# Attention scores of two heads on the two halves of TensorE's rows, wide and narrow key blocks in turn

## What was changed

The keys are copied as they come, head 0 on partitions 0 to 63 and head 1 on 64 to 127, and each score matmul contracts over its own 64 rows, the two heads' matmuls one after the other in the program. A turn has 8 visits of two heads in the order 0, 4, 1, 5, 2, 6, 3, 7. Wide blocks (0 to 3) use the PSUM pairs 0 and 1, one for each head; narrow blocks (4 to 7) share pair 3, one bank for each head, and their sign and zero test are taken for both heads in one instruction. Visit v waits until VectorE has passed both heads of visit v - 2. VectorE alone copies the keys, and most zero tests are no longer behind the wait for the exponential.

```diff
+ORDER = (0, 4, 1, 5, 2, 6, 3, 7)
+WIDE = SB // 2
+UNSIGNED = 7
+QUERY_AT, QUERY_TAKEN_AT, KEY_AT, KEY_TAKEN_AT = (0, 1), 4, (3, 4), 11
+def score_slot(i, h):
+    return (h, 0) if i < WIDE else (3, h * 512)
...
# ScalarE
-                nc.scalar.copy(kz[D:P, odd, 1, :], pair[2][D:P, :]).then_inc(k_taken[1], 1)
+                        act.wait_ge(masked_ready, it * BLOCKS + n - 3 + (i >= WIDE) + SCORE_CREDIT)
+                        if i < WIDE:
+                            k, c = score_slot(i, h)
+                            nc.scalar.activation(sign[:, n % MASK_SLOTS, 0:w], pair[k][:, c:c + w], ACT.Sign
+                                                 ).then_inc(signs_ready, 1)
+                        else:
+                            nc.scalar.activation(sign[:, n % MASK_SLOTS:n % MASK_SLOTS + 2, 0:w],
+                                                 pair[3][:, :].rearrange("p (h c) -> p h c", h=2)[:, :, 0:w], ACT.Sign
+                                                 ).then_inc(signs_ready, 1)
...
# VectorE
-                nc.vector.tensor_copy(kz[0:D, odd, 0, :], pair[2][0:D, :]).then_inc(k_taken[0], 1)
+                nc.vector.tensor_copy(kT[:, odd, :], pair[2][:, :]).then_inc(k_taken, 1)
-                        dve.wait_ge(exp_done, at + 1)
+                        if b == 0 and n in (0, 1, 2):
+                            dve.wait_ge(exp_done, at + (1, 1, 2)[n])
+                        if i < WIDE:
+                            dve.wait_ge(signs_ready, it * SIGNS + signs_before(v, h) + 1)
+                            nc.vector.tensor_scalar(sign[:, slot, 0:w], sign[:, slot, 0:w], 0.0, BIG, ALU.is_equal, ALU.mult)
+                        elif h == 0 and i != UNSIGNED:
+                            dve.wait_ge(signs_ready, it * SIGNS + signs_before(v) + 1)
+                            nc.vector.tensor_scalar(sign[:, slot:slot + 2, 0:w], sign[:, slot:slot + 2, 0:w], 0.0, BIG,
+                                                    ALU.is_equal, ALU.mult)
+                        if n >= MASK_SLOTS or b > 0:
+                            dve.wait_ge(exp_done, at + 1)
...
# TensorE
-                        pe.wait_ge(masked_ready, it * BLOCKS + slot_before(n) + 1 + SCORE_CREDIT)
-                            last = nc.tensor.matmul(pair[k][:, c + at:c + at + m], kz[:, odd, h, i * P:(i + 1) * P],
-                                                    qT[:, odd, i * P + at:i * P + at + m],
-                                                    start=True, stop=(at > 0))
-                            if at == 0:
-                                last = nc.tensor.matmul(pair[k][:, c:c + P], ident_b[:, :], triangle[:, :],
-                                                        start=False, stop=True)
+                        pe.wait_ge(masked_ready, it * BLOCKS + 2 * (v - 2) + 2 + SCORE_CREDIT)
                         for at in range(0, w, 512):
                             m = min(512, w - at)
+                            for h in range(2):
+                                k, c = score_slot(i, h)
+                                last = nc.tensor.matmul(pair[k][:, c + at:c + at + m],
+                                                        kT[h * D:(h + 1) * D, odd, i * P:(i + 1) * P],
+                                                        qT[h * D:(h + 1) * D, odd, i * P + at:i * P + at + m],
+                                                        start=True, stop=(at > 0))
+                        for h in range(2):
+                            k, c = score_slot(i, h)
+                            last = nc.tensor.matmul(pair[k][:, c:c + P], ident_b[:, :], triangle[:, :],
+                                                    start=False, stop=True)
                         last.then_inc(scores_ready, 1)
```

More of the change, by code:

```diff
@@ L68, with signs_before @@
 BLOCKS = 2 * SB
-QUERY_AT, QUERY_TAKEN_AT, KEY_AT, KEY_TAKEN_AT = (3, 4), 3, (7, 8), 8
-SIGNED = [n for n in range(BLOCKS) if n not in (0, 15)]
+ORDER = (0, 4, 1, 5, 2, 6, 3, 7)
+WIDE = SB // 2
+UNSIGNED = 7
+QUERY_AT, QUERY_TAKEN_AT, KEY_AT, KEY_TAKEN_AT = (0, 1), 4, (3, 4), 11
 SCORE_CREDIT = 5
 MASK_SLOTS = 4
[L76 to L87, removed]
+def score_slot(i, h):
+    return (h, 0) if i < WIDE else (3, h * 512)
+def signs_before(v, h=0):
+    return sum(2 if i < WIDE else 1 for i in ORDER[:v] if i != UNSIGNED) + h
+SIGNS = signs_before(SB)
 def build(nc, x, wq, wk, wvd, wvu, fq, fb, k1, k2, w_up, w_down, out):
@@ L126, in build @@
         qT = sb("qT", [P, 2, S], where=first)
-        kz = gates[:, :, :].rearrange("p f t -> p (f t)")[:, 0:4 * S].rearrange("p (o h s) -> p o h s", o=2, h=2)
+        kT = gates[:, :, :].rearrange("p f t -> p (f t)")[:, 0:2 * S].rearrange("p (o s) -> p o s", o=2)
         on_diag = sb("on_diag", [P, MASK_SLOTS, P], where=first)
@@ L200, in build @@
         q_taken = sem("q_taken")
-        k_taken = [sem(f"k_taken{h}") for h in range(2)]
-        keys_zeroed = sem("keys_zeroed")
+        k_taken = sem("k_taken")
         signs_ready = sem("signs_ready")
@@ L372, in take_queries @@
                 nc.scalar.mul(qT[:, odd, :], pair[2][:, :], -float(D) ** -0.5).then_inc(q_taken, 1)
-            def take_keys(it, odd):
-                act.wait_ge(proj_ready, it * 2 + 2)
-                act.wait_ge(keys_zeroed, 1)
-                nc.scalar.copy(kz[D:P, odd, 1, :], pair[2][D:P, :]).then_inc(k_taken[1], 1)
             def attend(p, last):
@@ L383, in signs @@
                     def signs(n):
-                        if n not in SIGNED:
+                        v, h = n // 2, n % 2
+                        i = ORDER[v]
+                        w = S - i * P
+                        if i == UNSIGNED or (i >= WIDE and h):
                             return
[L386 to L391, removed]
+                        act.wait_ge(scores_ready, it * SB + v + 1)
+                        act.wait_ge(masked_ready, it * BLOCKS + n - 3 + (i >= WIDE) + SCORE_CREDIT)
[7 more added lines that the diff above has]
+                                                 ).then_inc(signs_ready, 1)
                     act.wait_ge(stats_kept[odd], (p * (B // 2) + b // 2) * 3)
@@ L396, in attend @@
                     for n in range(BLOCKS):
-                        i, h = n // 2, n % 2
+                        i, h = ORDER[n // 2], n % 2
                         w = S - i * P
-                        signs(n + 1)
+                        if n + 1 < BLOCKS:
+                            signs(n + 1)
                         act.wait_ge(masked_ready, it * BLOCKS + n + 1 + SCORE_CREDIT)
@@ L405, in attend @@
                             take_queries(it + 1, 1 - odd)
-                        if n == KEY_TAKEN_AT and not (last and b == B - 1):
-                            take_keys(it + 1, 1 - odd)
             act.sem_inc(exp_done, MASK_SLOTS)
             take_queries(0, 0)
-            take_keys(0, 0)
             with act.Fori(0, PAIRS - 1) as p:
@@ L559, in keep_diagonal @@
                     scale=1.0, scalar=0.0, op0=ALU.mult, op1=ALU.add,
-                    accum_out=diag_now[:, odd, n // 2, n % 2:n % 2 + 1]).then_inc(diag_done, 1)
+                    accum_out=diag_now[:, odd, ORDER[n // 2], n % 2:n % 2 + 1]).then_inc(diag_done, 1)
             def attend(p, last):
@@ L567, in attend @@
                     for n in range(BLOCKS):
-                        i, h = n // 2, n % 2
+                        v, h = n // 2, n % 2
+                        i = ORDER[v]
                         w = S - i * P
                         at = it * BLOCKS + n
-                        dve.wait_ge(exp_done, at + 1)
[L573 to L577, removed]
-                        else:
-                            dve.wait_ge(scores_ready, at + 1)
-                            nc.vector.tensor_scalar(zeros, pair[k][:, c:c + w], 0.0, BIG, ALU.is_equal, ALU.mult)
@@ L581, in attend @@
[L581 to L585, removed]
+                        k, c = score_slot(i, h)
+                        slot = n % MASK_SLOTS
+                        if b == 0 and n in (0, 1, 2):
[7 more added lines that the diff above has]
+                                                    ALU.is_equal, ALU.mult)
+                        elif h == 0:
+                            dve.wait_ge(scores_ready, it * SB + v + 1)
+                            nc.vector.tensor_scalar(sign[:, slot:slot + 2, 0:w],
+                                                    pair[3][:, :].rearrange("p (h c) -> p h c", h=2)[:, :, 0:w], 0.0, BIG,
+                                                    ALU.is_equal, ALU.mult)
@@ L586, in attend @@
+                        if n >= MASK_SLOTS or b > 0:
+                            dve.wait_ge(exp_done, at + 1)
+                            if n >= MASK_SLOTS:
+                                keep_diagonal(n - MASK_SLOTS, odd)
+                            else:
+                                keep_diagonal(n - MASK_SLOTS + BLOCKS, 1 - odd)
+                            dve.drain()
```

(24 more changed lines are left out.)

## The program it belongs to

```python
# x: (4, 1024, 256); WQ, WK, WV_down: (16, 256, 64); WV_up: (16, 64, 256)
xn = _layernorm(x)
Q = jnp.einsum('bse,ned->nbsd', xn, WQ)
K = jnp.einsum('bse,ned->nbsd', xn, WK)
scores = jnp.einsum('nbsd,nbSd->nbsS', K, Q) / jnp.sqrt(jnp.float32(64))
scores = jnp.triu(scores)
scores = jnp.where(scores == 0, jnp.finfo(jnp.float32).min, scores)
attn = jax.nn.softmax(scores, axis=-1)
v_down = jnp.einsum('nbss,nbsd->nbsd', attn, inp_down)   # only the diagonal of attn is used
...
g = _silu(_L0_ffn_ref(xn, ...))   # product-key experts, the second stage of the kernel
x = x + (xn + delta_e) * g
```

## Where the time went without the edit

| | before |
|---|---|
| median of 3 runs | 2954.29 us (2953.64 to 2960.71) |
| the profiled execution: time, span | 2960.49 us, 2958.7 us |
| TensorE matmul busy | 2439.5 us (82%) |
| VectorE busy | 2492.0 us (84%) |
| ScalarE busy | 1385.2 us (47%) |
| mean granted TensorE clock | 0.923 |
| chain that ended last | TensorE 43%, VectorE 40%, ScalarE 4% |
| from 500 to 700 us (attention) | TensorE 177.24, VectorE 150.21, ScalarE 161.94 us busy of 200 |

### Profiler output for the unedited kernel

The page is one execution under the profiler, slowest core; times in us unless marked ns, Lnnn a source line. Parts: engine busy times, 40 slices in busy tenths (PEclk is TensorE's granted clock), DMA queues, the critical chain, the costliest instruction groups (busy, mean ns, idle before and its releaser), DMA issues.

```text
span 2958.7 us, 54135 instructions
## 1 busy us (share of the span) xinstructions
PE 2439.5 (82%) x16608; PEld 1700.5 (57%) x16608; DVE 2492.0 (84%) x10934; ACT 1385.2 (47%) x2359; POOL 246.0 (8%) x254
## 2 busy tenths in 40 slices
PE   5989889899989338888888888888888888888879
PEld 3444444344444237666676776666667767666667
DVE  4777778778777799999899999998999999989982
ACT  3878778788788322332423423324234133232331
POOL 0000000000000011010110110101101101011010
PEclk9999999999999759889898998898989988989979
DMA  5000000000010000000000000000000000000000
GB/s 153 5 1 4 1 5 4 1 4 4 1 61 1 4 1 1 9 8 2 9 1 9 9 2 9 8 2 9 1 9 9 2 9 8 2 9 2 7 8 4
DMA packets 36414, 29.65 MB, mean 10 GB/s; under 512 B 22256, under 2 KB 35568, under 8 KB 35824
## 3 DMA queue, kind: packets, MB, share of 16 engines
q1 hardware_dynamic: 36080, 25.73, 2.8%
HBM read 21.53 MB, written 4.19 MB: 9 GB/s over the span
## 4 chain that ended last, share of the span: by engine, by line
PE 43%; DVE 40%; issue 8%; ACT 4%; DVEq 3%; DMA 1%; SPq 0%; ACTq 0%; POOL 0%; POOLq 0%
PE pair L891 11%; PE pair L970 8%; PE pair L872 8%; PE pair L982 7%; DVE hot_p L751 6%; DVE hot_w L755 5%; DVE sc L643 3%; DVE best_at L647 3%; DVE chunks L804 3%; PE pair L1016 3%; DVE best_at L641 2%; DVE hot_f L749 2%; DVE best L645 2%; PE pair L957 2%; DVEq L585 2%
## 5 line engine op out<-in xcount | busy, mean ns | idle before, releaser
L891 PE MATMUL pair<-qT,gates 128*128 128x512 f32 (+3 forms) x1536 | 612.7, 526 | 103.6 <-DVE low_now L586 102.0
L982 PE MATMUL pair<-wup_sb,chunks 128*128 128x256 f32 x2048 | 511.4, 394 | 130.7 <-DVE chunks L804 95.6
L458 ACT ACTIVATE chunks<-pair 128x512 f32<-128x512 f32 x256 | 153.1, 598 | 965.8 <-PE pair L970 965.6
L982 PEld LDWEIGHTS pair<-wup_sb,chunks 128*128 128x128 f32 x2048 | 389.0, 195 | 242.6 <-DVE chunks L804 131.3
L970 PE MATMUL pair<-xnT,wdT 128*128 (+1 forms) x2048 | 489.0, 382 | 0.0
L891 PEld LDWEIGHTS pair<-qT,gates 128*128 128x128 f32 x1536 | 252.4, 196 | 357.0 <-issue 191.5
L586 DVE CUSTOM_DVE_ANT_0 masked<-pair,sign 128x512 f32<-128x512 f32 (+7 forms) x512 | 388.3, 758 | 67.4 <-issue 0.5
L401 ACT ACTIVATE masked<-masked,low_now 128x512 f32<-128x512 f32 (+7 forms) x512 | 396.0, 773 | 82.5 <-DVE low_now L586 69.8
L970 PEld LDWEIGHTS pair<-xnT,wdT 128*128 128x128 f32 x2048 | 386.7, 191 | 66.3 <-issue 17.7
L444 ACT ACTIVATE gates<-pair 128x512 f32<-128x512 f32 x256 | 270.8, 1058 | 267.6 <-PE pair L957 267.3
L957 PE MATMUL pair<-hot_w,hot_p 80*128 80x32 f16 x8192 | 253.5, 181 | 165.2 <-DVE hot_w L755 164.4
(11 more groups left out here) (115 smaller groups left out, 2817.3 us busy)
## 6 DMA issues: line engine op xcount, KB each, us to landing
gates<-in_L_attn_inputs_dram SPq DMA_DIRECT2D x4, 1024.0 KB, 9.5
wup_sb<-in_L_ffn_W_down_dram SPq DMA_DIRECT2D x1, 4096.0 KB, 18.5
wup_sb<-in_L_ffn_W_up_dram SPq DMA_DIRECT2D x1, 4096.0 KB, 12.3
x_in<-in_L_attn_inputs_dram SPq DMA_DIRECT2D x16, 256.0 KB, 2.8
out_dram<-y SPq DMA_DIRECT2D x16, 256.0 KB, 2.2
wvu_sb<-in_L_attn_WV_up_dram SPq DMA_DIRECT2D x1, 1024.0 KB, 18.9
wvd_sb<-in_L_attn_WV_down_dram SPq DMA_DIRECT2D x2, 512.0 KB, 18.9
wqk<-in_L_attn_WQ_dram SPq DMA_DIRECT2D x16, 64.0 KB, 2.2
```

The lines of the kernel that those rows point to most:

```text
L891: last = nc.tensor.matmul(pair[k][:, c + at:c + at + m], kz[:, odd, h, i * P:(i + 1) * P], qT[:, odd, i * P + at:i * P + at + m], start=Tr ...
L982: last = nc.tensor.matmul(pair[3][:, j * 512:j * 512 + E], gated[:, s % 2, f % UNIT, j * P:(j + 1) * P], wup_sb[:, f, :], start=(f == 0), ...
```

## Measured

The kernel now needs 6.2% more time.

The changed kernel takes 3137.9 us (3131.39 to 3143.3, 4 runs) against 2953.97 us before: a ratio of 1.0617, 95% interval 1.0591 to 1.0644. It is slower by 184 us, and the time lies outside the predicted range. The profiled execution spans 3136.5 us against 2958.7; the mean granted TensorE clock is 0.851 against 0.923.

A forecast was written before the change was run, and what follows sets the result against it. TensorE sets the old pace, then PSUM slots bound: four rounds of 3.4 + 3.4 us make 27.2, plus 0.1, about 27.3 us a turn against 28.8; 32 x 1.5 = 48, so 2954 - 48 = 2906 us, range 2850 to 3010.

The forecast's parts named there:

- The two heads overlap: TensorE's score matmuls: the two heads run at once on the two halves, taking about 65% of the old time.
- the forecast 20 us a turn: TensorE in attention: with the heads overlapping, it falls to some 20 us a turn.
- The path then turns to the PSUM slots: Attention's wide blocks: 3.4 us until VectorE can begin, then 3.4 us on VectorE; four rounds make 27.2 us a turn.
- Projections and ScalarE's queue add perhaps 0.1 us a turn: Attention turn: projections and ScalarE's queue add perhaps 0.1 us to the four rounds' 27.2 us.
- The clock: TensorE's score matmuls: each 512-column matmul priced as two passes of 0.47 us, 1.02 us with the fill.
- some 24 us a turn: VectorE in attention before the change: needs some 24 us of a 28.8 us turn, so it has slack.
- The rival named in the prediction: Attention's wide rounds: without overlap TensorE takes 1.5 us longer each, turn 33 us, kernel 3090 us; slower overall given 0.26.

## Looking back

### Why the prediction was wrong

The main cause of the slowdown is a wait that the new order made: TensorE, which works in program order, stood 3.70 us in the turn that was looked at, and 111.2 us over the 32 turns, in front of the next turn's key projection for ScalarE's copy of the queries, and the scores of the third wide block (one of the four with more than 512 queries) stood behind that projection. With the queries copied one step earlier (a turn has sixteen, one for each block and head), and nothing else changed, the kernel went from 3091.65 us, its time with the 25 idle instructions told below, to 2970.86 us: 121 us of the 184 lost. It isn't all the bare wait: part of it came through the clock, which was at one half for some 460 of the 1054 us of attention, and for some 240 of 930 us once the copy was earlier. Another 46 us of the loss came from the place of TensorE's code in the expert stage.

- *The two heads overlap.* Right, and better than forecast at the same clock. The prediction took 65% of the old time, since the code gives both passes of one head and then both of the other; eight passes of 512 and 384 columns took 1.77 us, and 3.21 us when each matmul contracted over all 128 rows, which is 55%. The Trainium skill, "TensorEngine Tiling (Array Packing)", Theoretical Speedup, gives up to 2 times for a contraction of 64; these two rows show 1.8. That the score matmuls as a whole came to 408.7 of 612.7 us, 67%, is luck: a better overlap at a slower clock. And TensorE didn't fall to the forecast 20 us a turn: it was busy 759 us in 32 turns of attention, 23.7 a turn, against 25.4 before.

- *The path then turns to the PSUM slots: when a wide block has been passed by VectorE, it takes 3.4 us until VectorE can begin the wide block two visits later, and then 3.4 us on VectorE, four times a turn.* Right in kind, and VectorE's part is right in size: in the turn that was looked at, 32.4 us long, its four stretches of work sum to 13.6 us, as forecast. The four stretches up to them sum to 18.7 us in place of 13.6. For the second and the fourth wide block they are near the forecast, 801.0 to 804.74 (3.7 us) and 817.97 to 821.23 (3.3 us). For the first the stretch is 5.3 us, up to 829.48, and for the third 6.4 us, 808.3 to 814.73. The first is long by the clock, its eight passes taking 3.78 us for the 1.8 reckoned; the third by the step that follows.

- *Projections and ScalarE's queue add perhaps 0.1 us a turn.* This is the step that failed. It put the key projection at next to nothing without asking what it waits for. The query copy sits after the exponential of step 4 (steps count from 0), that exponential is released by VectorE's pass of the same step, and the chain from there (copy 1.00 us, projection 3.43 us at the half clock, scores, sign) ends in VectorE again. Over the attention stage TensorE waited 111.2 us for the copy. When the copy was one step earlier, VectorE's waits for signs fell by 120 us, 87 of them in front of wide blocks and 33 in front of narrow ones. The constants of the diff that say where the copy and the projection stand (step 4, visits 3 and 4) were in view, and laying them beside a turn's timeline would have shown it.

- *The clock.* The prediction priced all passes at the full clock, 0.47 us each. The changed TensorE has gaps, and after them the granted clock falls from 1.00 to 0.50, that is from 2.4 to 1.2 GHz: its mean from 500 to 700 us was 0.96 before and 0.77 after. The passes in front of VectorE's wait are the first after a gap, so they were the slow ones, 3.78 us for eight. With 16 matmuls of no use put into the gap before each turn, on top of the earlier query copy, the kernel went from 2970.86 to 2939.23 us, though they did their work in only about half of the turns. The Trainium skill, "TensorE: Matmul & The Clock Gate", The HAM clock gate, says the throttled state is the default and activity releases it; the trace agrees, the same passes at 3.59 us after an idle gap and 1.99 us after a filled one.

- *Only attention was looked at.* The attention code of TensorE became 25 instructions shorter, and with it the expert stage's code moved. A group of tokens there went from 118.1 to 121.4 us. With 25 instructions that do nothing put back between the stages the kernel took 3091.65 us in place of 3137.9, and a group 117.8 us: 46 us, a quarter of the loss, from where the code lies. The Trainium skill, "Runtime: NRT & Kernel Launch", Instruction fetch mechanics, says that instructions come in blocks of fixed size and that a branch out of the loaded ones stalls the engine; the second gap went away when the code moved by 25 instructions, which fits, but the fetch itself was not measured, so that mechanism is only argued.

One reading was off without bearing on the outcome: VectorE was put at some 24 us a turn, and its busy time before was 150.21 of 200 us, 21.6 us a turn.

The account: 3137.9 - 46 (code place) - 121 (query copy) - 32 (part of the clock) = 2939 us, 15 us under the kernel before. The rival named in the prediction, no overlap of the two heads and 3090 us, was not what happened: the time ended on its side, for other reasons. With each matmul over all 128 rows, and so without the overlap, the changed kernel took 3197.96 us, only 60 us more: as long as that wait stands, little of TensorE's gain from the two halves reaches the time. What the halves are worth with the earlier copy, and how far the kernel would go with the clock held in every turn, wasn't tried; VectorE still waits 1.8 us before the first wide block in nearly all of the turns that the added matmuls helped.

### What to carry to other kernels

When a change makes the bounding engine faster, lay the new order of one period beside the timeline of the old one and follow each cross-engine hand-over, not only the sums: an in-order engine passes on the wait of every side job placed ahead of critical work. TensorE made less busy can be slower exactly where it is waited for, so compare the granted clock before crediting saved passes. And when a stage that nobody touched changes its time, look for gaps in it that no other engine ended, and shift its code by the number of instructions removed before it.

### What the runs showed of the hardware that wasn't expected

Moving the code of a loop by 25 instructions cost 3.3 us in each pass of 118 us, by a second gap of 1.87 us and some 1.4 us more in the matmuls behind it, which ran at the half clock for longer. The matmuls of two heads on 64 rows each are two passes apiece, issued as two and two, and still overlapped well: 1.77 us for eight passes, against 3.21 over all 128 rows. And 512 added matmuls whose results nobody reads made the kernel 32 us faster, 2939.23 for 2970.86 us, by keeping TensorE's clock up ahead of the next turn in about half of the turns.
